# The causal mask of single-head score banks: a TensorE product, or an addend in VectorE's maximum

### What is the reference?

```python
att = jnp.einsum('bhqd,bhkd->bhqk', q, k) * (1.0 / np.sqrt(D))
causal = jnp.tril(jnp.ones((T, T), dtype=bool))
att = jnp.where(causal, att, -jnp.inf)
att = jax.nn.softmax(att, axis=-1)
y = jnp.einsum('bhqk,bhkd->bhqd', att, v)
```

### What does the change do?

The mask products are left only where a bank holds several heads. For a bank of one head on the diagonal (widths 384 and 512, 16 banks in a step, 512 in all) VectorE's reduction is replaced by a memset of one column and one instruction that reads the bank and a mask row tile from SBUF, adds them, multiplies by -1, writes the result back over the bank and takes its minimum into the column of `neg`. The mask row, 128x512 in float32, is a new constant, loaded once before the attention; TensorE and VectorE wait for it at the start.

```diff
+        "c_mask_row": np.where(np.arange(HALF)[None, :] > p[:, None] + HALF - P, np.float32(NEG), np.float32(0)).astype(np.float32),
...
+        mask_row = m.sb("mask_row", [P, HALF])
+        own_beat = m.sb("own_beat", [P, HG * KT])
...
-            for dst, src in ((identb, c_identb), (mask_q, c_mask_q)):
+            for dst, src in ((identb, c_identb), (mask_q, c_mask_q), (mask_row, c_mask_row)):
...
-            pe.wait_ge(const_in, 16 * 2)
+            pe.wait_ge(const_in, 16 * 3)
...
-                    diagonal = HALF * c + w == (i + 1) * P
+                    by_matmul = HALF * c + w == (i + 1) * P and len(heads) > 1
                     for at, j in enumerate(heads):
                         mm = pe.matmul(bank[:, at * w:(at + 1) * w], Q[s.slot][0:KROWS, j, i * P:(i + 1) * P],
-                                       K[s.slot][0:KROWS, j, HALF * c:HALF * c + w], start=True, stop=not diagonal)
-                        if diagonal:
+                                       K[s.slot][0:KROWS, j, HALF * c:HALF * c + w], start=True, stop=not by_matmul)
+                        if by_matmul:
                             mm = pe.matmul(bank[:, (at + 1) * w - P:(at + 1) * w], identb[:, :], mask_q[:, :], start=False, stop=True)
...
+            dve.wait_ge(const_in, 16 * 3)
...
-                    dve.tensor_reduce(neg[:, c, :].rearrange("p (j i) -> p j i", i=KT)[:, heads.start:heads.stop, i],
-                                      bank[:, 0:len(heads) * w].rearrange("p (j k) -> p j k", k=w), AX.X, ALU.max,
-                                      negate=True).then_inc(ring_done, 1)
+                    if len(heads) == 1 and HALF * c + w == (i + 1) * P:
+                        at = heads.start * KT + i
+                        dve.memset(own_beat[:, at:at + 1], 0.0)
+                        dve.tensor_tensor_reduce(bank[:, 0:w], bank[:, 0:w], mask_row[:, HALF - w:HALF], -1.0, 3e38,
+                                                 ALU.add, ALU.min, neg[:, c, at:at + 1]).then_inc(ring_done, 1)
+                    else:
+                        dve.tensor_reduce(neg[:, c, :].rearrange("p (j i) -> p j i", i=KT)[:, heads.start:heads.stop, i],
+                                          bank[:, 0:len(heads) * w].rearrange("p (j k) -> p j k", k=w), AX.X, ALU.max,
+                                          negate=True).then_inc(ring_done, 1)
```

More of the change, by code:

```diff
@@ L354, in uses, with phase_attention @@
         return self.lap + self.k // self.LAP
-def phase_attention(nc, q_parts, v_aug, c_identb, c_mask_q, y_heads, inv_d, slots_x):
+def phase_attention(nc, q_parts, v_aug, c_identb, c_mask_q, c_mask_row, y_heads, inv_d, slots_x):
     STEPS = B * G
@@ L2490, in attention_mixer_axis_attention_experts @@
                                            gate_w, shared_gate_w, shared_gate_up, shared_down, expert_gate_up, expert_down,
-                                           c_ident, c_identb, c_mask_q, c_cos, c_sin, c_before, c_expert, out):
+                                           c_ident, c_identb, c_mask_q, c_mask_row, c_cos, c_sin, c_before, c_expert, out):
     def scratch(name, shape, dt=F32):
@@ L2506, in attention_mixer_axis_attention_experts @@
     phase_qkv(nc, x, w_attn, b_attn, c_ident, c_cos, c_sin, q_parts, v_aug)
-    phase_attention(nc, q_parts, v_aug, c_identb, c_mask_q, y_heads, inv_d, slots_x)
+    phase_attention(nc, q_parts, v_aug, c_identb, c_mask_q, c_mask_row, y_heads, inv_d, slots_x)
     phase_mix(nc, x, y_heads, w_proj, b_proj, w_r, w_k, w_v, mu_r, mu_k, c_ident, x_mid)
```

### What does the profiler show before the change?

One profiled execution on the slowest core, in us unless ns is written; L12 is line 12 of the kernel. 1 busy time (PEld: TensorE's weight loads), 2 busy tenths in 40 slices (PEclk: granted clock), 3 DMA queues, 4 the chain that ended last, 5 costly groups with the idle time before them and its releaser, 6 DMA issues. The chain is left out here.

```text
span 3344.2 us, 47955 instructions
## 1 busy us (share of the span) xinstructions
PE 2512.8 (75%) x13304; PEld 1382.2 (41%) x13304; DVE 2316.0 (69%) x3855; ACT 1197.5 (36%) x2079; POOL 1719.2 (51%) x2154
## 2 busy tenths in 40 slices
PE   7885899999999999768886666666437777488654
PEld 4553233333333333246653433333215554465332
DVE  6775787777777777335652999999977999223535
ACT  2332265656556565535542222222111111241113
POOL 6776133333333333323320699999952777337772
PEclk9887699999999999979997888888658888799777
DMA  4455765656556465132211000000012422785214
GB/s 144 160 182 152 183 93 87 98 88 97 91 89 100 83 97 82 37 92 76 84 61 60 0 25 26 30 33 13 13 37 94 130 79 60 255 308 161 65 53 151
DMA packets 283455, 315.08 MB, mean 94 GB/s; under 512 B 56210, under 2 KB 233991, under 8 KB 280196
## 3 DMA queue, kind: packets, MB, share of 16 engines
q1 hardware_dynamic: 260868, 270.39, 34.4%
q0 software_dynamic: 21248, 33.95, 3.3%
q10 hardware_dynamic: 1152, 8.39, 0.6%
HBM read 213.68 MB, written 122.69 MB: 101 GB/s over the span
## 5 line engine op out<-in xcount | busy, mean ns | idle before, releaser
L734 DVE TENSOR_REDUCE att_neg<-att_ps_ring 128x1 f32<-128x512 f32 (+3 forms) x1216 | 762.0, 659 | 271.9 <-PE att_ps_ring L633 215.8
L700 ACT ACTIVATE att_probs<-att_ps_t 128x1024 f32<-128x1024 f32 (+3 forms) x768 | 583.4, 808 | 462.5 <-PE att_ps_t L650 462.2
L630 PE MATMUL att_ps_ring<-att_K,att_Q 96*128 96x512 bf16 (+3 forms) x1536 | 471.3, 344 | 67.4 <-DMA att_V<-v_aug 35.0
L650 PE MATMUL att_ps_t<-att_Q,att_K 99*128 99x512 bf16 (+3 forms) x1536 | 359.8, 329 | 34.1 <-issue 16.4
L630 PEld LDWEIGHTS att_ps_ring<-att_K,att_Q 96*128 96x128 bf16 x1536 | 147.4, 99 | 464.5 <-DVE att_neg L734 355.4
L606 POOL TENSOR_TENSOR att_beat<-att_idle 128x1 f32<-128x1 f32 x512 | 99.9, 195 | 458.5 <-ACT att_probs L700 457.3
L664 PE MATMUL att_ps_o<-att_probs,att_V 128*32 128x512 f32 (+3 forms) x3072 | 334.2, 507 | 1.7 <-POOL att_probs L607 1.1
L1337 PE MATMUL ax_ps_in<-ax_wi,ax_xT 128*128 128x512 f32 (+2 forms) x768 | 274.8, 488 | 11.5 <-ACT ax_xT L1397 11.1
L1261 POOL TENSOR_TENSOR ax_pv<-ax_v,ax_pr 128x2048 f32<-128x2048 f32 x60 | 271.9, 4531 | 1.2 <-POOL ax_pr L1283 0.3
L1468 DVE TENSOR_TENSOR ax_prod<-ax_qkd 128x2048 f32<-128x2048 f32 x64 | 226.6, 3550 | 30.8 <-ACT ax_qkd L1412 29.3
L595 POOL TENSOR_TENSOR att_y_sb<-att_o_sb,att_inv_wide 128x512 f32<-128x512 f32 x64 | 79.8, 1268 | 270.2 <-DMA att_inv_wide<-inv_d 270.2
(11 more groups left out here) (240 smaller groups left out, 4639.2 us busy)
## 6 DMA issues: line engine op xcount, KB each, us to landing
q_parts<-qkv_parts SPq DMA_DIRECT2D x64, 384.0 KB, 3.6
att_Q<-q_parts SPq DMA_DIRECT2D x192, 128.0 KB, 6.4
att_K<-q_parts SPq DMA_DIRECT2D x192, 128.0 KB, 6.8
v_aug<-qkv_va SPq DMA_DIRECT2D x16, 1024.0 KB, 6.6
att_V<-v_aug SPq DMA_DIRECT2D x32, 512.0 KB, 10.4
att_inv_wide<-inv_d SPq DMA_DIRECT2D x32, 512.0 KB
ex_wgu<-fn_expert_gate_up_w_dram SPq DMA_DIRECT2D x64, 256.0 KB, 3.9
qkv_xin<-in_L_attn_x_dram SPq DMA_DIRECT2D x16, 512.0 KB
```

The costliest lines, as they stand in the source:

```text
L630: mm = pe.matmul(bank[:, at * w:(at + 1) * w], Q[s.slot][0:KROWS, j, i * P:(i + 1) * P], K[s.slot][0:KROWS, j, HALF * c:HALF * c + w], sta ...
L650: mm = pe.matmul(ps_t[:, hp, x, 0:w], K[s.slot][0:KROWS + SPLITS, j, kt * P:(kt + 1) * P], Q[s.slot][0:KROWS + SPLITS, j, q0:q0 + w], star ...
L700: act.activation(probs[:, a % BUFS, 2 * hp:2 * hp + 2, 0:w], ps_t[:, hp, :, 0:w], ACT.Exp, scale=SCALE).then_inc(exp_done, 1)
L734: dve.tensor_reduce(neg[:, c, :].rearrange("p (j i) -> p j i", i=KT)[:, heads.start:heads.stop, i], bank[:, 0:len(heads) * w].rearrange("p ...
```

### What were the times without the change?

| what | value |
|---|---|
| time, median of 3 (lowest to highest) | 3353.89 us (3346.24 to 3356.56) |
| the profiled execution's own time | 3345.64 us |
| its span, mean granted TensorE clock | 3344.2 us, 0.861 |
| PE busy over the span | 2512.8 us (75%) |
| DVE busy | 2316.0 us (69%) |
| ACT busy | 1197.5 us (36%) |
| POOL busy | 1719.2 us (51%) |
| mask products (L633) | 1024, 208.1 us, mean 228 ns |
| reductions of the ring's banks (L734), all shapes | 1216, 762.0 us, mean 659 ns |

### What was predicted before the run?

It took TensorE and VectorE, tied by a ring of two score banks, to bound the attention, VectorE slower in bursts. About 32 us of VectorE's addition less 11 us of TensorE's saving gave about +20 us, 3373 us, range 3335 to 3410.

### What happened to the run time?

The kernel needs nearly the same time, 0.29% more.

The kernel after takes 3359.96 us, against 3351.94 us for the kernel before, medians of 20 runs each: a ratio of 1.0029, 95% interval 1.0019 to 1.0038. It is slower by 0.29%: 8 us between the medians, about 10 us by the ratio. The forecast was 3373 us, 0.57% slower. The spans of the profiled executions are 3355.2 us after and 3344.2 us before.

The account below looks back on a forecast made before the run.

Parts of the forecast that it names:

- VectorE loses more than TensorE gains: First attention, about 32 steps: VectorE gains 35 to 71 us of work, TensorE loses 28; about +20 us in all.
- TensorE's saving: Attention: 512 mask products of 128 columns removed from TensorE, about 54 ns each, 28 us in all.
- 40% of it: Share of TensorE's 28 us saving taken to count in the kernel's time, 11 us.
- VectorE's addition: On 512 banks: memsets, 30 us, plus 10 to 80 ns each for the new instruction, 5 to 41 us; 35 to 71.
- 60% of that: Share of VectorE's addition taken to reach the end, about 32 us of 53, since the ring's bursts are its own.
- the ring's waits: Attention's two score banks: TensorE waits for banks VectorE still reduces; weight loads idle 355 us, mostly but not wholly hidden.
- The rival outcome: Attention: VectorE's idle time, 24%, absorbs its addition; nearly all TensorE's 28 us comes off, about 3330 us; faster had chance 0.20.

Follow-up runs that it names:

- VectorE's part alone: Kernel after with the 512 mask products put back beside VectorE's addend, so these banks are masked twice; 3343.67 us, 1.0009 of the kernel before.

### Why was the prediction right in direction and wrong in its reason?

**The main cause.** The attention's 32 steps are not paced by TensorE and VectorE but by a chain of transfers in SyncE's queue that closes on itself once a step: broadcast of the inverse softmax sums, scaling, stores of y, next loads, next inverses. It takes about 31.5 us. The change makes the undisturbed step, one in which TensorE is not stopped by that queue or by the turn of its loop over four steps, *shorter*, 30.64 to 30.37 us. TensorE then comes to the start of a step still earlier before its rows of maxima, which stand in the queue behind a 512 KB broadcast: its waits for them grew from 15.5 to 31.0 us (23.5 us in a second trace of the same kernel), and after some of them it ran on at the 1.2 GHz level, in 6 and 7 steps instead of 2. Steps that wait for rows cost 26.7 us more than before, 16.0 of it in longer waits and some 11 with the lowered clock; the undisturbed step gave back 7.8 (29 x 0.27). What shows it as the cause is one move: with eight stores of that queue put a step later in both kernels, the waits fall to 3.4 and 4.4 us, the queue waits for ScalarE's copy of the attention outputs in all 32 steps instead of 9 and 11, and the same change makes the kernel 10 us faster, 3323.3 to 3313.0 us.

**That VectorE loses more than TensorE gains, so that the step gets longer: this step failed.** The direction of the forecast, slower, came out, but by luck: the step it rested on has the wrong sign, and the sum had no term for SyncE's queue, where the time was lost. The sizes and shares, one by one:

- TensorE's saving was forecast as 28 us (512 products of 54 ns). Its busy time in an undisturbed step fell from 29.72 to 28.82 us, 0.90 us, or 29 us in 32 steps. That was right.
- 40% of it was to count. With that part alone (the mask products left out, the plain reduction kept) the undisturbed step fell by 0.70 us, so there it was some 77%; in the kernel's time it was nothing that can be told from zero.
- VectorE's addition was forecast as 35 to 71 us. Its busy time in an undisturbed step rose from 24.38 us, with TensorE's part alone, to 25.30, so by 0.92 us, 29 us in all: under the range. The memset of 59 ns was added as if it stood in line, but it runs inside the 698 ns instruction. The read of the accumulator, 141 ns, had no term of its own; the next reduction starts beside it. The Trainium skill, "VectorE: DVE Perf Modes", section "Two Vector instructions with no wait between them", says that an operation which also writes out its accumulator is two instructions. The trace agrees: 512 main parts and 512 reads. In effect one bank's result is 0.06 us later (0.75 us after the start instead of 0.69).
- 60% of that was to reach the end. It lengthened the undisturbed step by 0.43 us (by 0.49 with the mask products kept beside it), about 47%.
- The sum by these numbers is -0.27 us a step, -9 us in 32, where the forecast had +20.

**That the ring's waits, 355 us of idle weight loads, mark what paces the step: the reading failed.** Those waits are real, and both engines' work does move the undisturbed step. But the list of who waited for whom in the trace before had a smaller row that mattered more, TensorE's wait for the rows of maxima, 15.5 us in 13 of 32 steps. Its sum is small because a wait shows only the excess of the queue's chain over the engines' step; that it returns in 13 steps is the sign. With TensorE's 0.70 us a step taken away and nothing added, the kernel took 0.9996 of before (0.9985 to 1.0007); with VectorE's part alone 1.0009 (0.9998 to 1.0021).

**The rival outcome, all of TensorE's 28 us coming off, 3330 us.** It didn't come (3353.9 less 28 is 3326, not 3330, which changes nothing here). Even without VectorE's part TensorE's saving gave nothing that can be told from zero.

**Size.** The forecast of +19 us, against 8 to 10 us measured, was an overestimate with a mechanism that isn't the one at work, so its nearness in time is no support for it.

**What stays open.** The waits and the lowered clock explain where the time went, and not why the whole change costs 0.3% while TensorE's part alone, with a still shorter step, costs nothing. Over 29 steps, all that exceeded the undisturbed step came to 32 us at a step of 31.13 us (VectorE's part alone), 46 at 30.64 (before), 71 and 63 at 30.37 (after, two traces), and 59 and 69 at 29.94 (TensorE's part alone, without and with the change's new tiles and load). So from 30.64 to 30.37 us it grew by 17 to 25 us for 8 us gained, and from there to 29.94 us it didn't grow. Two traces of one step length differ by 8 to 10 us, and there is one trace at 30.64, so how steep the growth is there is uncertain, and why it is so stays open; that the longer waits bring more of the lower clock is part of it. The same tiles and load without VectorE's instructions gave 1.0007 (0.9993 to 1.0021): no cost of theirs is shown, and one of 0.1 or 0.2% isn't excluded. That the rows wait behind the broadcast is read from the traces; rows issued ahead of it were not tried. The Trainium skill, "DMA: Bandwidth & Descriptors", section "Two DMAs through the same engine are not ordered", says that within one queue of one DMA engine descriptors start in order. The waits for the rows, which end 0.34 to 0.80 us after POOL starts on the broadcast's data, fit that.

### What carries over to other kernels?

Before costing a change to two busy engines, look for a third chain that closes on itself once a step, and compare its period with the undisturbed step: here 31.5 us in SyncE's queue against 30.64 us on TensorE, shown by a small wait that recurred in 13 of 32 steps. If such a chain paces the loop, shortening the compute buys waits, and on TensorE waits of 1.6 to 4.5 us were followed here, though not each time, by some 3 to 10 us at half clock, so that a saving can turn into a loss. Fix the chain first and judge the change again: the same edit was worth +10 us before and -10 us after eight stores were moved.

### What did the runs show of the hardware that was not expected?

- After a wait of 3.22 us TensorE's granted clock stood at 0.50 for about 10 us of dense work, and two 512-column products took 1.03 us instead of 0.60. After the other waits for rows that lowered it in that trace it stayed there for some 3 or 7 us. The length of the wait alone doesn't decide it: a step with a wait of 1.99 us kept 1.00 in the kernel after, and one with 1.79 us fell to 0.95 with TensorE's part alone.
- The combined add, scale and minimum over 512 columns, PSUM to PSUM, took 698 ns against 685 for the plain reduction, and 568 against 554 at 384 columns. Its accumulator read of 141 ns and a memset of 59 ns overlapped with its neighbours.
- The turn of TensorE's loop stopped it for 2.9 to 3.6 us, five times in the attention, in all 22 to 29 us with the lower clock that followed, wherever no wait for rows fell into the same steps; in the kernel before:

```profile
708.78 1.03 PE L650 MATMUL att_ps_t<-att_Q,att_K 99*128 99x512 bf16 x2 [3.42 <-issue]
```
